# First attention of a two-block layer: exp stored as one 32-bit integer, split by bit position

## The chip, the cores and the metric

One Trainium2 chip, one of its cores. The metric is device microseconds from the first to the last instruction of the kernel on that core; three runs of the kernel before gave 1972.41, 1973.88 and 1975.55 us (median 1973.88). All engines are named as the profile names them: PE (matmuls; PEld is its weight load, which overlaps them), ACT (ScalarE), DVE (VectorE), POOL (GpSimd) and SP (the queue that issues DMAs).

## The reference, cut to what matters

The program is two gated blocks on 2048 tokens of 128 features. The change lies in the attention of the first block: 16 heads of 64 features, softmax over all 2048 keys.

```python
Q = (x @ Wq.T + bq).reshape(B, N, H, HD)      # N = 2048, H = 16, HD = 64
K = (x @ Wk.T + bk).reshape(B, N, H, HD)
V = (x @ Wv.T + bv).reshape(B, N, H, HD)
scores = jnp.einsum('bnhd,bmhd->bhnm', Q, K)
scores = scores * (SCALE * adaptive_scale)[None, :, None, None] / TEMP
w = jax.nn.softmax(scores, axis=-1)
attn = jnp.einsum('bhnm,bmhd->bnhd', w, V).reshape(B, N, H * HD)
y = x + (attn @ Wo.T + bo)
```

## The kernel before, in words

The kernel is written engine by engine, with semaphores set by hand. In `attention_of_first_block` a **step** k (0 to 63 within a head) is one tile of 128 keys against one block of 512 queries: 4 query blocks times 16 key tiles. 16 heads of 64 steps make 1024 steps. Two steps make a **group**.

- Scores. PE makes 128x512 scores in two matmuls (lines 890 and 891; the second one also subtracts the row maximum) into one of three PSUM banks. Before it writes bank k % 3 it waits for the exp of step k-3.
- Exp. ACT writes `prob` as f32 into one of five buffers (line 979), after the value matmuls of step k-5.
- Low part. `prob_high` is `prob` read as bf16 at its upper half, in place. `lower` (line 742) writes `prob_low = prob - prob_high` as fp16, a `tensor_tensor` with two SBUF inputs. It runs on POOL for 12 of 16 key tiles and on DVE for tiles 2, 6, 10 and 14 (`ON_VECTOR`). Each of the two has its own semaphore.
- Values. `pv` (lines 841, 843, 844) runs three steps late, at the end of a group: for each of 4 query tiles, `prob_high` against the upper fp16 part of the values with a column of ones, `prob_high` against their lower part, and `prob_low` against the upper part. That is 12 matmuls with 64 or 65 columns per step, all of them with a fresh weight load.
- Preparation of the next head, in the same steps: projections at steps 0 to 3 (PE 901, ACT 970, DVE 1048 and 1050, then DMAs), 64 **row maxima** from step 8 on (PE 916 makes 128x512 scores into one of two PSUM banks, DVE 1071 reduces them), one per step and two at steps 12, 16, 20, 24, 28, 32, 40, 44, 48 and 56, and at step 8 a DVE copy of the next head's values into `v_head` (line 1087). The last head has no such work.
- Ends of blocks: DVE 1031 and 1034 at steps 3, 19, 35 and 51; jobs T, W and N (transposes, the output projection with DVE 1041, the maxima's row) at fixed steps.

The order on DVE within a step is written out by hand: projection, job, maxima, copy of values, then `lower` of the step before, then the end of a block. An instruction waits in that order, so a `lower` that waits for its exp or for a port holds the maxima behind it, and PE's line 916 waits for the maxima of two units before:

```python
ge(pe, max_taken, x.g * MU + (u - 1))
pe.matmul(bank(M_BANK + u % 2), q_row[nxt][0:HD + 1, nt * P:(nt + 1) * P],
          blk(k_stack[nxt], mb)[0:HD + 1, :], start=True, stop=True).then_inc(max_mm, 1)
```

`run` writes heads 0, 1, 14 and 15 out as straight code and runs heads 2 to 13 as six passes of a loop over pairs of heads, on every engine. Ahead of head 0 a stage of the same shape makes the values (ACT 989 and 990, POOL 1016) and head 0's preparation.

Of the kernel before, what the change touches and what calls it, by code (L numbers as in the profile page):

```python
# [6 lines left out]

# [1 line left out]

# [4 lines left out]
F32R = mybir.dt.float32r  # L16
BF16 = mybir.dt.bfloat16
F16 = mybir.dt.float16
ALU = mybir.AluOpType
ACT = mybir.ActivationFunctionType  # L20
AX_X = mybir.AxisListType.X
# [4 lines left out]
NT = N // P  # L26
# [3 lines left out]
H = 16  # L30
HD = 64
VW = 2 * HD + 1
E0 = 8
FT0 = 4
E1 = 9
# [51 lines left out]
def ge(eng, sem, value):  # L87

    if isinstance(value, Count):
        value = value.value() if isinstance(value.i, int) else base(eng, sem, value) + value.plus  # L90
    if not (isinstance(value, int) and value <= 0):
        eng.wait_ge(sem, value)
# [490 lines left out]
W_BANK = 7  # L583
MU = NT * NB

ON_VECTOR = (2, 6, 10, 14)
NV = len(ON_VECTOR)


PROJ_AT = {0: 0, 1: 1, 2: 2, 3: 3}  # L590


# [28 lines left out]
def before(k, n):  # L621


    return k - n + 1 if k >= n else next(j + 1 for j in range(-1, -STEPS, -1) if (j + STEPS) % n == k)


def lower_on_vector(mt):
    return mt in ON_VECTOR


def lower_count(k, on_vector):

    full, part = divmod(k, NT)
    n = sum(lower_on_vector(m) == on_vector for m in range(part))
    return full * (NV if on_vector else NT - NV) + n


def attention_of_first_block(nc, K):

    ps, ident, xnT, yT = K.ps, K.ident, K.xnT, K.yT  # L640
# [2 lines left out]
    with ExitStack() as ctx:  # L643
# [2 lines left out]
        two = lambda n, w, dt=F32: [sb(f"{n}{s}", w, dt) for s in range(2)]  # L646
        q_stack, k_stack = two("q_stack", N, F32R), two("k_stack", N, F32R)
        q_row, k_low = two("q_row", N, F32R), two("k_low", N, F32R)
        v_head = two("v_head", NT * VW, F16)
        w_kq = two("w_kq", P)  # L650
        head_cols = two("head_cols", 2)
        kq_cols = two("kq_cols", 2)
# [2 lines left out]
        kq32 = two("kq32_", BLK)  # L655
        maxima, top = sb("maxima", MU), sb("top", NT)
        row = ctx.enter_context(nc.sbuf_tensor("minus_max", [NT // 2, 2 * P], F32R))
        prob, prob_low = sb("prob", PBUF * BLK), sb("prob_low", PBUF * BLK, F16)
        o_rz = two("o_rz", TPB)
        ctxt = sb("contexts", NT * P)  # L660
        ctxT = sb("contextsT", BLK)
        prob_high = prob[:, :].bitcast(BF16).rearrange("p (n two) -> p n two", two=2)[:, :, 1]
        O = ps[:, O_BANK:O_BANK + 2, 0:TPB * OW].rearrange("p b (j w) -> p b j w", w=OW)

        wv, v_bias, all_ones = ctxt[:, 0:H * HD], q_row[1][:, H * HD:2 * H * HD], q_row[1][:, 0:P]
        v_bias_low, v32 = k_stack[1][0:1, 0:H * HD], prob
        bv = ctxt[0:1, H * HD:2 * H * HD]
        v_loaded, v_bias_step, v_bias_ready = (sem(f"v_{n}") for n in ("loaded", "bias_step", "bias_ready"))  # L670
        v_mm, v_high, v_low, y_started = (sem(n) for n in ("v_mm", "v_high", "v_low", "y_started"))

        constants_set = sem("constants_set")
        V_BIAS_SET, ZEROS_SET, K_ONES_SET, V_ONES_SET = 2, 3, 5, 6
        w_loaded = [sem(f"qk_w_loaded{s}") for s in range(2)]
        wo_loaded = sem("wo_loaded")
        row_sent = [sem(f"row_sent{n}") for n in range(2)]
# [4 lines left out]
        job_ready, job_done = sem("job_ready"), sem("job_done")  # L682
        rounded, split = sem("kq_rounded"), sem("kq_split")
        max_mm, max_taken, top_ready = sem("max_mm"), sem("max_taken"), sem("top_ready")
        v_moved = sem("v_moved")
        scored, exp_done, low_pool, low_vector, pv_done = (
            sem(n) for n in ("scored", "exp_done", "low_pool", "low_vector", "pv_done"))
        o_rz_ready, ctx_ready = sem("o_rz_ready"), sem("ctx_ready")
        block = ctx.enter_context(nc.Block())

# [33 lines left out]
        def run(eng, body):  # L724
# [8 lines left out]
            BASES.clear()  # L733
            body(Half(H // 2 - 1, 0))
            body(Half(H // 2 - 1, 1, prep=False))

        def lower(eng, x, k, done):

            ge(eng, exp_done, x.h * STEPS + (k + 1))

            ge(eng, pv_done, x.h * STEPS + before(k, PBUF))
            eng.tensor_tensor(blk(prob_low, k % PBUF), blk(prob, k % PBUF), blk(prob_high, k % PBUF),  # L742
                              ALU.subtract).then_inc(done, 1)

        def value(u, first):

# [74 lines left out]
        def _(pe):  # L821
            def pv(x, k):

                own = k >= 0
                h, s, k = (x.h, x.s, k) if own else (x.h - 1, 1 - x.s, k + STEPS)
                nb, mt = divmod(k, NT)
                if lower_on_vector(mt):
                    ge(pe, low_vector, h * (NB * NV) + lower_count(k + 1, True))
                else:
                    ge(pe, low_pool, h * (NB * (NT - NV)) + lower_count(k + 1, False))  # L830
                if mt == 0:

                    ge(pe, ctx_ready, h * NB + (nb - 1))
                    if nb == 0:
                        ge(pe, v_moved, h + 1)
                at = k % PBUF * BLK
                buf = lambda t, j: t[:, at + j * P:at + (j + 1) * P]
                v = v_head[s][:, mt * VW:(mt + 1) * VW]
                for j in range(TPB):
                    o = O[:, nb % 2, j, :]  # L840
                    pe.matmul(o, buf(prob_high, j), v[:, 0:OW], start=(mt == 0 and j == 0), stop=False,  # L841
                              skip_group_check=True)
                    pe.matmul(o[:, 0:HD], buf(prob_high, j), v[:, OW:VW], start=False, stop=False, skip_group_check=True)  # L843
                    mm = pe.matmul(o, buf(prob_low, j), v[:, 0:OW], start=False, stop=(mt == NT - 1),  # L844
                                   skip_group_check=True)
                mm.then_inc(pv_done, 1)

# [102 lines left out]
        @block.scalar  # L950
        def _(act):
            def job(x, k):
                kind, n = x.jobs[k]
                if kind == "W":
                    return
                ge(act, job_ready, x.job(k) + 1)
                nxt = 1 - x.s
                if kind == "N":
                    ge(act, row_sent[n], x.g * 16)
                    act.activation(row[:, n * P:(n + 1) * P], ps[0:NT // 2, W_BANK, 0:P], ACT.Copy,  # L960
                                   scale=-1.0).then_inc(job_done, 1)
                else:
                    act.activation(ctxT[:, :], bank(W_BANK), ACT.Copy).then_inc(job_done, 1)

            def projection(x, n):
                nxt = 1 - x.s
                ge(act, proj_ready, x.g * NB + (n + 1))
                ge(act, cols_step, x.g * 2 + 2)
                ge(act, split, x.g * NB + (n - 1))
                act.activation(kq32[n % 2][:, :], bank(M_BANK + n % 2), ACT.Identity, bias=kq_cols[nxt][:, 1:2],  # L970
                               scale=kq_cols[nxt][:, 0:1]).then_inc(proj_done, 1)

            def body(x):
                for k in range(STEPS):
                    if x.main:
                        ge(act, scored, x.h * STEPS + (k + 1))

                        ge(act, pv_done, x.h * STEPS + before(k, PBUF))
                        act.activation(blk(prob, k % PBUF), bank(k % SB), ACT.Exp).then_inc(exp_done, 1)  # L979
                    if k in x.jobs:  # L980
                        job(x, k)
                    if x.prep and k in PROJ_AT:
                        projection(x, PROJ_AT[k])
                    if not x.main and k in VALUES_AT:
                        u = VALUES_AT[k]
                        act.wait_ge(v_mm, u + 1)

                        ge(act, v_low, u - PBUF + 1)
                        act.activation(blk(v32, u % PBUF), bank(u % SB), ACT.Copy)
                        act.activation(value(u, 0), by_head(bank(u % SB)), ACT.Copy).then_inc(v_high, 1)  # L990
                if not x.main:
                    act.wait_ge(v_low, VALUE_UNITS)

            run(act, body)
            for k in TURN[0]:
                job(tail(), k)

        @block.gpsimd
        def _(pool):
# [7 lines left out]
                pool.memset(k_low[s][HD:HD + 1, :].bitcast(F32), 1.0).then_inc(constants_set, 1)  # L1007

            pool.wait_ge(constants_set, K_ONES_SET)
            pool.memset(values[:, :, :, HD], 1.0).then_inc(constants_set, 1)  # L1010

            def body(x):
                if not x.main:
                    for u in range(VALUE_UNITS):
                        pool.wait_ge(v_high, u + 1)
                        pool.tensor_tensor(value(u, HD + 1), by_head(blk(v32, u % PBUF)), value(u, 0),
                                           ALU.subtract).then_inc(v_low, 1)
                if x.main:
                    for k in range(STEPS):
                        if not lower_on_vector(k % NT):  # L1020
                            lower(pool, x, k, low_pool)

            run(pool, body)

        @block.vector
        def _(dve):
# [25 lines left out]
            def body(x):  # L1052
                nxt = 1 - x.s
                for k in range(STEPS):
# [12 lines left out]
                    if x.prep:  # L1067
# [9 lines left out]
                        if k == (8 if x.main else STEPS - 1):  # L1077
# [3 lines left out]
                            else:  # L1081
# [2 lines left out]
                                dve.wait_ge(v_low, VALUE_UNITS)  # L1084
                                dve.wait_ge(y_started, 1)
                            head = (x.h + 1).value()
                            dve.tensor_copy(v_head[nxt][:, :].rearrange("p (t w) -> p t w", w=VW),
                                            values[:, :, head, :]).then_inc(v_moved, 1)
                    if x.main and lower_on_vector((k - 1) % NT):
                        lower(dve, x, k - 1, low_vector)  # L1090
                    if x.main and k % NT == LAG:
                        if k >= NT:
                            contexts(x.h, x.s, k // NT - 1)
# [515 lines left out]
```

## Time and profile before

| | |
|---|---|
| median of three runs | 1973.88 us (1972.41 to 1975.55) |
| the profiled execution: span | 1973.7 us |
| PE busy | 1797.3 us, 91% |
| PE weight loads busy | 1337.1 us, 68% |
| DVE busy | 1483.2 us, 75% |
| POOL busy | 1190.1 us, 60% |
| ACT busy | 1040.5 us, 53% |
| heads 0 to 15 of the first attention | from 376 to 1680 us of the span, 1304 us |

The profile has no time outside its span; the span is 0.2 us under the median. A busy share is modelled from the matmuls' ends, which overlap the next matmul's start, so that a PE that waits a little can still show as busy; the distance from one matmul's start to the next of the same line tells more. A wait is put down to the engine whose semaphore came last.

### The profile page before, as it was taken

How to read it: one execution, taken by the hardware profiler on the slowest of the kernel's cores; microseconds unless marked ns; L12 is line 12 of the kernel's file. 1: busy time of each engine (PE TensorE's matmuls, PEld its weight loads, DVE VectorE, ACT ScalarE, POOL GpSimd, SP SyncE). 2: the span in 40 equal slices, each digit the busy share in tenths (PEclk: the TensorE clock that was granted, in tenths of full speed). 3: DMA queues.
4: the chain of work that ended last, by engine and by line, in shares of the span. 5: the costliest groups of instructions: out<-in, count | busy, mean ns of one | idle time of the engine just before them, and what ended most of it. 6: DMA issues, size and time to landing. Idle time of an engine off the chain costs nothing. (4 is left out here: it accounts for less than half of the span.)

```text
span 1973.7 us, 50059 instructions
## 1 busy us (share of the span) xinstructions
PE 1797.3 (91%) x17669; PEld 1337.1 (68%) x17669; DVE 1483.2 (75%) x2424; ACT 1040.5 (53%) x1824; POOL 1190.1 (60%) x991
## 2 busy tenths in 40 slices
PE   4788977899999999999999999999999999498998
PEld 2566653567777767767776776776777677255886
DVE  5588886788888868868877886886888872653787
ACT  2477764545455445544544544454554456266554
POOL 0255534656567657757765775775776668022997
PEclk7799998999999999999999999999999999689999
DMA  1111102202022020210202102020120200101221
GB/s 56 55 65 65 53 1 58 45 2 46 2 47 45 4 48 2 46 30 21 46 3 48 32 17 48 2 46 9 42 46 2 46 2 2 34 0 53 88 88 51
DMA packets 36999, 68.91 MB, mean 35 GB/s; under 512 B 8570, under 2 KB 21506, under 8 KB 32515
## 3 DMA queue, kind: packets, MB, share of 16 engines
q1 hardware_dynamic: 36756, 65.64, 13.0%
q8 instruction: 156, 2.56, 0.5%
q14 instruction: 87, 0.71, 0.1%
HBM read 30.61 MB, written 1.19 MB: 16 GB/s over the span
## 5 line engine op out<-in xcount | busy, mean ns | idle before, releaser
L742 POOL TENSOR_TENSOR prob_low<-prob 128x512 f16<-128x512 f32 x768 | 879.3, 1160 | 425.6 <-ACT prob L979 399.5
L979 ACT ACTIVATE prob<-ps 128x512 f32<-128x512 f32 x1024 | 604.3, 598 | 628.8 <-PE ps L891 562.7
L1071 DVE TENSOR_REDUCE maxima<-ps 128x1 f32<-128x512 f32 x1024 | 685.6, 687 | 185.8 <-PE ps L916 182.2
L890 PE MATMUL ps<-q_stack,k_stack 128*128 128x512 f32 x1024 | 455.0, 444 | 18.2 <-issue 17.6
L916 PE MATMUL ps<-k_stack,q_row 65*128 65x512 f32 x1024 | 439.1, 433 | 30.2 <-DVE maxima L1071 29.3
L841 PEld LDWEIGHTS ps<-v_head,prob 128*128 128x128 bf16 x4096 | 375.4, 97 | 115.2 <-issue 61.8
L841 PE MATMUL ps<-v_head,prob 128*128 128x65 f16 x4096 | 435.2, 194 | 1.8 <-DVE prob_low L742 1.5
L843 PE MATMUL ps<-v_head,prob 128*128 128x64 f16 x4096 | 430.8, 195 | 0.0
L844 PE MATMUL ps<-v_head,prob_low 128*128 128x65 f16 x4096 | 429.1, 192 | 0.0
L891 PE MATMUL ps<-q_row,k_low 65*128 65x512 f32 x1024 | 407.4, 398 | 0.0
L843 PEld LDWEIGHTS ps<-v_head,prob 128*128 128x128 bf16 x4096 | 381.8, 98 | 10.9 <-issue 10.6
L844 PEld LDWEIGHTS ps<-v_head,prob_low 128*128 128x128 f16 x4096 | 381.3, 99 | 0.0
L916 PEld LDWEIGHTS ps<-k_stack,q_row 65*128 65x128 f32 x1024 | 193.5, 189 | 126.5 <-DVE maxima L1071 78.4
L742 DVE TENSOR_TENSOR prob_low<-prob 128x512 f16<-128x512 f32 x256 | 234.4, 916 | 54.3 <-ACT prob L979 54.3
L890 PEld LDWEIGHTS ps<-q_stack,k_stack 128*128 128x128 f32 x1024 | 194.5, 190 | 55.6 <-issue 29.7
L891 PEld LDWEIGHTS ps<-q_row,k_low 65*128 65x128 f32 x1024 | 196.8, 192 | 38.1 <-issue 9.6
L488 POOL TENSOR_TENSOR f_hidden<-f_hidden,f_weight 128x512 f32<-128x512 f32 x64 | 98.0, 1536 | 122.0 <-ACT f_hidden L470 122.0
L1525 POOL TENSOR_TENSOR f_product<-f_product,f_weight 128x512 f32<-128x512 f32 x72 | 121.4, 1710 | 53.1 <-DMA f_weight<-combine 41.2
L526 DVE TENSOR_TENSOR f_hidden_lo<-f_hidden,f_hidden_hi 128x512 fp32r<-128x512 f32 x128 | 130.3, 1057 | 0.0
L470 ACT ACTIVATE f_hidden<-ps,f_b 128x512 f32<-128x512 f32 x128 | 88.0, 689 | 42.1 <-PE ps L401 33.0
L901 PE MATMUL ps<-xnT,w_kq 128*128 128x512 f32 x128 | 75.9, 681 | 21.7 <-DMA head_cols<-in_a_cols 18.6
L461 ACT ACTIVATE f_hidden_hi<-f_hidden 128x512 fp32r<-128x512 f32 x128 | 79.9, 625 | 10.3 <-POOL f_hidden L488 10.3
(232 smaller groups left out, 2151.2 us busy)
## 6 DMA issues: line engine op xcount, KB each, us to landing
f_weight<-combine SPq DMA_DIRECT2D x17, 1024.0 KB, 4.7
q_row<-k_stack SPq DMA_DIRECT2D x64, 128.0 KB, 2.3
k_stack<-k_stack SPq DMA_DIRECT2D x64, 128.0 KB, 2.3
k_low<-q_stack SPq DMA_DIRECT2D x16, 512.0 KB, 4.4
q_stack<-q_row SPq DMA_DIRECT2D x16, 512.0 KB, 4.4
f_w_raw<-in_f_w SPq DMA_DIRECT2D x16, 256.0 KB, 2.8
f_w_raw<-in_f_w SPq DMA_DIRECT2D x27, 128.0 KB, 2.1
x_in<-in_x SPq DMA_DIRECT2D x4, 256.0 KB, 3.8
```

The source lines that it names most:

```text
L488: eng.tensor_tensor(blk(hr, k % SLOTS), blk(hr, k % SLOTS), blk(cb[half], k // FT0), ALU.mult).then_inc(weighted[k % 2], 1)
L526: dve.tensor_tensor(blk(h_lo, k), blk(hr, k), blk(h_hi, k).bitcast(F32), ALU.subtract).then_inc(h_low, 1)
L742: eng.tensor_tensor(blk(prob_low, k % PBUF), blk(prob, k % PBUF), blk(prob_high, k % PBUF), ALU.subtract).then_inc(done, 1)
L841: pe.matmul(o, buf(prob_high, j), v[:, 0:OW], start=(mt == 0 and j == 0), stop=False, skip_group_check=True)
L843: pe.matmul(o[:, 0:HD], buf(prob_high, j), v[:, OW:VW], start=False, stop=False, skip_group_check=True)
L844: mm = pe.matmul(o, buf(prob_low, j), v[:, 0:OW], start=False, stop=(mt == NT - 1), skip_group_check=True)
L890: pe.matmul(bank(k % SB), k_stack[cur][:, m], blk(q_stack[cur], nb), start=True, stop=False)
L891: pe.matmul(bank(k % SB), k_low[cur][0:HD + 1, m], blk(q_row[cur], nb)[0:HD + 1, :], start=False, stop=True).then_inc(scored, 1)
L916: pe.matmul(bank(M_BANK + u % 2), q_row[nxt][0:HD + 1, nt * P:(nt + 1) * P], blk(k_stack[nxt], mb)[0:HD + 1, :], start=True, stop=True).th ...
L979: act.activation(blk(prob, k % PBUF), bank(k % SB), ACT.Exp).then_inc(exp_done, 1)
L1071: dve.reduce_max(maxima[:, at:at + 1], bank(M_BANK + u % 2), AX_X).then_inc(max_taken, 1)
L1525: pool.tensor_tensor(blk(hu, k), blk(hu, k), blk(cb[s], b), ALU.mult).then_inc(h_ready, 1)
```

## The change

Exp gets a bias of ln(2^25) from a [128, 1] tile and writes a 32-bit integer. Its upper half, read as fp16 in place, is the high part; its lower half is read as a 16-bit unsigned integer, multiplied by 2^-24 and written as fp16 by one `tensor_scalar` on POOL, for all 16 key tiles. Values and the column of ones are scaled by 2^5, and a second copy of the upper part of the values, scaled by 2^-16, stands against the low part. `lower` and its split between POOL and DVE go away, with one semaphore for the low part in place of two. POOL's part is written out for all 16 heads rather than looped. The DVE copy of a head's values is followed by a wait on itself and a second DVE operation that makes the scaled copy, and the first `pv` of a head waits for that one.

```diff
-        prob, prob_low = sb("prob", PBUF * BLK), sb("prob_low", PBUF * BLK, F16)
+        prob, prob_low = sb("prob", PBUF * BLK, I32), sb("prob_low", PBUF * BLK, F16)
+        exponent = sb("exponent", 1)
-        prob_high = prob[:, :].bitcast(BF16).rearrange("p (n two) -> p n two", two=2)[:, :, 1]
+        prob_high = prob[:, :].bitcast(F16).rearrange("p (n two) -> p n two", two=2)[:, :, 1]
+        prob_rest = prob[:, :].bitcast(U16).rearrange("p (n two) -> p n two", two=2)[:, :, 0]
...
-                if lower_on_vector(mt):
-                    ge(pe, low_vector, h * (NB * NV) + lower_count(k + 1, True))
-                else:
-                    ge(pe, low_pool, h * (NB * (NT - NV)) + lower_count(k + 1, False))
+                ge(pe, low_done, h * STEPS + (k + 1))
...
-                        ge(pe, v_moved, h + 1)
+                        ge(pe, v_scaled, h + 1)
...
+                v_rest = v_small[s][:, mt * OW:(mt + 1) * OW]
...
-                    mm = pe.matmul(o, buf(prob_low, j), v[:, 0:OW], start=False, stop=(mt == NT - 1),
+                    mm = pe.matmul(o, buf(prob_low, j), v_rest, start=False, stop=(mt == NT - 1),
...
-                        act.activation(blk(prob, k % PBUF), bank(k % SB), ACT.Exp).then_inc(exp_done, 1)
+                        act.activation(blk(prob, k % PBUF), bank(k % SB), ACT.Exp, bias=exponent[:, :]).then_inc(exp_done, 1)
...
-                        act.activation(blk(v32, u % PBUF), bank(u % SB), ACT.Copy)
-                        act.activation(value(u, 0), by_head(bank(u % SB)), ACT.Copy).then_inc(v_high, 1)
+                        act.activation(blk(v32, u % PBUF), bank(u % SB), ACT.Copy, scale=V_SCALE)
+                        act.activation(value(u, 0), by_head(bank(u % SB)), ACT.Copy, scale=V_SCALE).then_inc(v_high, 1)
...
-                        if not lower_on_vector(k % NT):
-                            lower(pool, x, k, low_pool)
-
-            run(pool, body)
+                        ge(pool, exp_done, x.h * STEPS + (k + 1))
+                        ge(pool, pv_done, x.h * STEPS + before(k, PBUF))
+                        pool.tensor_scalar(blk(prob_low, k % PBUF), blk(prob_rest, k % PBUF), P_LOW, None,
+                                           ALU.mult).then_inc(low_done, 1)
+
+            body(Half(0, 1, main=False))
+            for h in range(H):
+                body(Half(h // 2, h % 2, prep=h < H - 1))
...
-                            dve.tensor_copy(v_head[nxt][:, :].rearrange("p (t w) -> p t w", w=VW),
-                                            values[:, :, head, :]).then_inc(v_moved, 1)
-                    if x.main and lower_on_vector((k - 1) % NT):
-                        lower(dve, x, k - 1, low_vector)
+                            by_tile = v_head[nxt][:, :].rearrange("p (t w) -> p t w", w=VW)
+                            dve.tensor_copy(by_tile, values[:, :, head, :]).then_inc(v_moved, 1)
+                            ge(dve, v_moved, x.g + 1)
+                            dve.tensor_scalar(v_small[nxt][:, :].rearrange("p (t w) -> p t w", w=OW), by_tile[:, :, 0:OW],
+                                              V_LOW_SCALE, None, ALU.mult).then_inc(v_scaled, 1)
```

## Rows read from the trace of the kernel before

**Rows 1.** Stretches (heads 2, 14, 15): length, busy PE, PEld, DVE, ACT, POOL, clock, DMA.

```profile
543.40:622.40 79.00, 77.76 (x982) 59.87 (x978) 63.86 (x103) 41.26 (x72) 56.04 (x48) 1.00 0.14 30
...
1533.90:1618.60 84.70, 79.68 (x977) 59.69 (x977) 71.55 (x103) 41.35 (x71) 50.74 (x49) 1.00 0.13 28
1618.60:1680.00 61.40, 61.39 (x938) 48.43 (x938) 17.43 (x28) 36.89 (x67) 52.14 (x49) 1.00 0.01 2
```

**Rows 2.** Who waited for whom from 376 to 1680 us, PE, then its weight loads.

```profile
PE ps L916 <- DVE maxima L1071: 24.8, 62, 1.1
PE ps L890 <- issue: 17.6, 5, 3.7
PE ps L841 <- DVE prob_low L742: 1.5, 1, 1.5
...
PEld ps L916 <- DVE maxima L1071: 66.6, 141, 1.0
```

**Rows 3.** Timeline of PE: start and length of matmuls, in heads 4, 7 and 14.

```profile
740.94 0.40 PE L890 MATMUL ps<-q_stack,k_stack 128*128 128x512 f32 x1
...
743.11 0.48 PE L890 MATMUL ps<-q_stack,k_stack 128*128 128x512 f32 x1
...
1009.28 0.40 PE L890 MATMUL ps<-q_stack,k_stack 128*128 128x512 f32 x1
...
1012.25 0.48 PE L890 MATMUL ps<-q_stack,k_stack 128*128 128x512 f32 x1
...
1567.46 0.40 PE L890 MATMUL ps<-q_stack,k_stack 128*128 128x512 f32 x1
...
1570.36 0.48 PE L890 MATMUL ps<-q_stack,k_stack 128*128 128x512 f32 x1
```

**Rows 4.** Timeline of DVE and POOL in the same group of head 14, then of head 4.

```profile
1567.20 1.42 DVE L742 TENSOR_TENSOR prob_low<-prob 128x512 f16<-128x512 f32 x1
...
1567.03 1.04 POOL L742 TENSOR_TENSOR prob_low<-prob 128x512 f16<-128x512 f32 x1 [2.26 <-ACT prob L979]
...
740.68 0.68 DVE L742 TENSOR_TENSOR prob_low<-prob 128x512 f16<-128x512 f32 x1
...
740.68 1.58 POOL L742 TENSOR_TENSOR prob_low<-prob 128x512 f16<-128x512 f32 x1 [1.49 <-ACT prob L979]
```

**Rows 5.** Line 742 alone: duration ns min/median/max, first and last start.

```profile
L742 POOL TENSOR_TENSOR prob_low<-prob x768: 1034/1042/1593, 376.7 to 1679.4; 128x512 f16<-128x512 f32 x192
L742 DVE TENSOR_TENSOR prob_low<-prob x256: 679/684/1528, 381.7 to 1678.8; 128x512 f16<-128x512 f32 x128
```

**Rows 6.** POOL's groups by line and shape: busy, mean ns, idle before.

```profile
L488 POOL TENSOR_TENSOR f_hidden<-f_hidden,f_weight 128x512 f32<-128x512 f32 x64 | 98.0, 1536 | 122.0 <-ACT f_hidden L470 122.0
...
L1290 POOL TENSOR_TENSOR f_x_lo<-xn1T,f_x_hi 128x512 fp32r<-128x512 f32 x4 | 5.1, 1268 | 0.3
...
L1288 POOL CAST f_x_hi<-xn1T 128x512 fp32r<-128x512 f32 x4 | 2.4, 612 | 0.0
```

**Rows 7.** Timeline of PE in head 15: two groups without maxima.

```profile
1662.97 0.48 PE L890 MATMUL ps<-q_stack,k_stack 128*128 128x512 f32 x1
...
1664.74 0.48 PE L890 MATMUL ps<-q_stack,k_stack 128*128 128x512 f32 x1
```

**Rows 8.** ACT's groups by line and shape: exp, and a bias read from a tile.

```profile
L979 ACT ACTIVATE prob<-ps 128x512 f32<-128x512 f32 x1024 | 604.3, 598 | 628.8 <-PE ps L891 562.7 <-PE ps L844 28.5
L470 ACT ACTIVATE f_hidden<-ps,f_b 128x512 f32<-128x512 f32 x128 | 88.0, 689 | 42.1 <-PE ps L401 33.0 <-DMA f_weight<-combine 7.3 <-issue 0.8
```

**Rows 9.** DVE's groups by line and shape: maxima and copy of values.

```profile
L1071 DVE TENSOR_REDUCE maxima<-ps 128x1 f32<-128x512 f32 x1024 | 685.6, 687 | 185.8 <-PE ps L916 182.2
...
L1087 DVE COPY v_head<-values 128x2064 f16 x12 | 11.2, 933 | 0.0
```

**Rows 10.** Weight loads by line: bf16 at every second element, fp16 dense.

```profile
L841 PEld LDWEIGHTS ps<-v_head,prob 128*128 128x128 bf16 x4096 | 375.4, 97 | 115.2 <-issue 61.8 <-POOL prob_low L742 40.5 <-DVE prob_low L742 1.6
...
L844 PEld LDWEIGHTS ps<-v_head,prob_low 128*128 128x128 f16 x4096 | 381.3, 99 | 0.0
```

More of the change, by code:

```diff
@@ L10 @@
+import math
 from contextlib import ExitStack
@@ L18 @@
 F16 = mybir.dt.float16
+I32, U16 = mybir.dt.int32, mybir.dt.uint16
 ALU = mybir.AluOpType
@@ L32 @@
 VW = 2 * HD + 1
+P_ONE = 2.0 ** 25
+P_LOW = 2.0 ** -24
+V_SCALE = 2.0 ** 5
+V_LOW_SCALE = 2.0 ** -16
 E0 = 8
@@ L584 @@
 MU = NT * NB
-ON_VECTOR = (2, 6, 10, 14)
-NV = len(ON_VECTOR)
 PROJ_AT = {0: 0, 1: 1, 2: 2, 3: 3}
@@ L624, in before @@
     return k - n + 1 if k >= n else next(j + 1 for j in range(-1, -STEPS, -1) if (j + STEPS) % n == k)
[L627 to L635, printed above, removed]
 def attention_of_first_block(nc, K):
@@ L648, in attention_of_first_block @@
         q_row, k_low = two("q_row", N, F32R), two("k_low", N, F32R)
-        v_head = two("v_head", NT * VW, F16)
+        v_head, v_small = two("v_head", NT * VW, F16), two("v_small", NT * OW, F16)
         w_kq = two("w_kq", P)
@@ L661, in attention_of_first_block @@
         ctxT = sb("contextsT", BLK)
-        prob_high = prob[:, :].bitcast(BF16).rearrange("p (n two) -> p n two", two=2)[:, :, 1]
+        prob_high = prob[:, :].bitcast(F16).rearrange("p (n two) -> p n two", two=2)[:, :, 1]
+        prob_rest = prob[:, :].bitcast(U16).rearrange("p (n two) -> p n two", two=2)[:, :, 0]
         O = ps[:, O_BANK:O_BANK + 2, 0:TPB * OW].rearrange("p b (j w) -> p b j w", w=OW)
         wv, v_bias, all_ones = ctxt[:, 0:H * HD], q_row[1][:, H * HD:2 * H * HD], q_row[1][:, 0:P]
-        v_bias_low, v32 = k_stack[1][0:1, 0:H * HD], prob
+        v_bias_low, v32 = k_stack[1][0:1, 0:H * HD], prob[:, :].bitcast(F32)
         bv = ctxt[0:1, H * HD:2 * H * HD]
@@ L673, in attention_of_first_block @@
         constants_set = sem("constants_set")
-        V_BIAS_SET, ZEROS_SET, K_ONES_SET, V_ONES_SET = 2, 3, 5, 6
+        V_BIAS_SET, ZEROS_SET, K_ONES_SET, V_ONES_SET, EXPONENT_SET = 2, 3, 5, 6, 7
         w_loaded = [sem(f"qk_w_loaded{s}") for s in range(2)]
@@ L684, in attention_of_first_block @@
         max_mm, max_taken, top_ready = sem("max_mm"), sem("max_taken"), sem("top_ready")
-        v_moved = sem("v_moved")
-        scored, exp_done, low_pool, low_vector, pv_done = (
-            sem(n) for n in ("scored", "exp_done", "low_pool", "low_vector", "pv_done"))
+        v_moved, v_scaled = sem("v_moved"), sem("v_scaled")
+        scored, exp_done, low_done, pv_done = (sem(n) for n in ("scored", "exp_done", "low_done", "pv_done"))
         o_rz_ready, ctx_ready = sem("o_rz_ready"), sem("ctx_ready")
@@ L735, in run @@
             body(Half(H // 2 - 1, 1, prep=False))
[L737 to L743, printed above, removed]
         def value(u, first):
@@ L988, in body @@
                         ge(act, v_low, u - PBUF + 1)
-                        act.activation(blk(v32, u % PBUF), bank(u % SB), ACT.Copy)
-                        act.activation(value(u, 0), by_head(bank(u % SB)), ACT.Copy).then_inc(v_high, 1)
+                        act.activation(blk(v32, u % PBUF), bank(u % SB), ACT.Copy, scale=V_SCALE)
+                        act.activation(value(u, 0), by_head(bank(u % SB)), ACT.Copy, scale=V_SCALE).then_inc(v_high, 1)
                 if not x.main:
+                    act.wait_ge(constants_set, EXPONENT_SET)
                     act.wait_ge(v_low, VALUE_UNITS)
@@ L1009, in _ @@
             pool.wait_ge(constants_set, K_ONES_SET)
-            pool.memset(values[:, :, :, HD], 1.0).then_inc(constants_set, 1)
+            pool.memset(values[:, :, :, HD], V_SCALE).then_inc(constants_set, 1)
+            pool.wait_ge(constants_set, V_ONES_SET)
+            pool.memset(exponent[:, :], math.log(P_ONE)).then_inc(constants_set, 1)
             def body(x):
```

## The prediction

> **What bounds the kernel now.** The page's shares (PE 91%, DVE 75%, POOL 60%) are means over unlike stages, so I cut the span first. The change touches heads 0 to 15, 1304 us of the 1973.7, or 1304 / 1024 = 1.273 us a step. In a head with maxima PE shows as busy for 77.76 of 79.00 us, or 79.68 of 84.70 [rows 1]: it is the bound, and the question is how much of its time is waiting. The waits say that its matmuls stood still for 24.8 us (62 times) for DVE's maxima and its weight loads for 66.6 us; the low part itself stopped it for 1.5 us [rows 2]. The first figure is too low, because a matmul's modelled end hides part of a wait, and the second too high, because a weight load can wait behind a running matmul.
>
> So I read PE's timeline, from one start of line 890 to the next but one, which is a group. With two row maxima and nothing in the way a group takes 743.11 - 740.94 = 2.17 us; the same group in head 14 takes 1570.36 - 1567.46 = 2.90, and the one at step 44 in head 7 takes 1012.25 - 1009.28 = 2.97 [rows 3]. Heads 0 to 14 have 150 groups that begin at one of the ten steps with a doubled maximum. 79 of them take 2.16 to 2.19 us; above that floor (a T job's 0.44 us taken off in seven of them) all 150 lie 41.9 us in sum: 20.4 in heads 0, 1 and 14, and 21.5 in the twelve looped heads, 1.8 each. The 41.9 lies between the two figures of the waits.
>
> What makes these waits is DVE's `lower`. Where POOL has begun first (1567.03 against 1567.20) DVE's takes 1.42 us and three maxima queue up behind it; where both begin at once (740.68) DVE wins with 0.68 and POOL takes 1.58 [rows 4]. Alone the operation takes 679 ns on DVE and 1034 on POOL, and up to 1528 and 1593 otherwise [rows 5]: the two engines hold each other up, and PE pays through the maxima.
>
> **The change, part by part.**
> *DVE's 256 `lower` go.* 16 per head, 234 us of DVE. What is left on DVE in a group is two or three maxima at 687 ns [rows 9] and at most one other operation of about 0.6 us: 2.0 us against 2.17, or 2.7 against about 2.5 with three, which the two banks smooth out. So the maxima keep up and I credit the whole 41.9 us. Head 0 also loses the 1.5 us in which PE waited for DVE's low part [rows 2]. Together 43.4.
>
> *POOL does all 1024.* No row shows this operation. Below it lies the one-input conversion of the same size, 612 ns; above it the two-input operations, 1034 ns [rows 5], 1268 and, beside a busy DVE, 1536 [rows 6]. Cheaper than 612 would change nothing in what follows. It has one input, as the row of 612, so I take 0.65 us and keep 0.61 to 1.54. What matters is three thresholds. Head 15 has no maxima and its groups take 1664.74 - 1662.97 = 1.77 us [rows 7], so up to 0.88 us POOL is hidden everywhere. At 1.04 head 15 is POOL's: 64 x 1.04 = 66.6 us against 61.4 [rows 1]. Above about 1.25 the whole stage is. At 0.65 POOL works 42 us in a head of about 80: no cost. Its code written out rather than looped costs nothing as long as it has this slack; heads 0, 1, 14 and 15 are written out already.
>
> *Exp reads its bias from a tile.* 689 against 598 ns [rows 8], 91 ns each, 94 us of ACT. The int32 output has no row; I take nothing for it, and 0.2 us would do no harm. Two exps take 1.38 us of the shortest group's 1.77 [rows 7], and scores are made three steps ahead of the values, so PE's own work hides it. Without that cover, in head 15 at worst, 32 x 0.18 = 6 us.
>
> *PE.* The number of matmuls and loads stays. fp16 weights at every second element have no row; bf16 ones there take 97 ns and dense fp16 ones 99 [rows 10], so nothing, within 2 ns x 8192 loads = 16 us either way if none of it overlapped. The wait for one semaphore in place of two costs nothing.
>
> *The second copy of the values.* One more DVE operation at step 8 of heads 0 to 14 (and one ahead of head 0, behind which little waits). 16 x 65 = 1040 elements in the layout of line 1087, whose 2064 take 933 ns [rows 9]: 1040 / 2064 x 0.933 = 0.47 us, plus about 0.13 for the wait on the first copy, 0.6. At the maxima's pace, one element at a time, it would be 1040 / 512 x 0.687 = 1.4. I take 0.6, the nearest row by layout. Queued behind it on DVE are the yT addition (even heads) and the maxima of steps 9 to 11, and PE waits for those: in even heads the group at step 10 is already up to 0.4 us late. So I count it in full: 15 x 0.6 = 9 us (7 to 21).
>
> *Values scaled, memset of the exponent.* The copies of lines 989 and 990 get an immediate scale, and the memset runs ahead of the stage: nothing, and at most 64 x 0.09 = 6 us if the scale cost what a bias from a tile costs.
>
> Sum: 43.4 - 9 = 34 us off. 1973.9 - 34 = **1940 us**, on the median, which the profiled span meets within 0.2.
>
> **The rivals.**
> *POOL at the price of two inputs (1.04 us).* For it: a 16-bit integer source and two conversions may cost what a second input costs. Head 15 then loses 66.6 - 61.4 = 5 us, and in the others 2.08 of each 2.17 us leaves no room where DVE still takes the port (conversions and subtractions in steps 1 to 4, the copies): I put 0.6 us a head on it, about one clash of the kind seen above, 9 us. 1940 + 14 = 1954.
>
> *POOL becomes the bound (slower).* The place is line 742's successor on POOL, which every `pv` waits for; it decides from 1304 / 1024 = 1.27 us per operation. Integer input done in several passes would do that. Priced at the 1536 ns of line 488 [rows 6]: 1024 x 1.536 = 1573 against 1304, 269 us more: 2243 us. Against it: the operations on POOL of this size lie at 612 to 1268 when DVE leaves it alone. The Trainium skill, GPSIMD Engine Reference, introduction, says that GpSimd is the wrong choice for ordinary elementwise arithmetic, VectorE being roughly twice as fast. By that ratio on 684 ns the operation would take 1.37 us, and the sum would be an estimate of 1024 x 1.37 = 1403, about 2070 us. The trace has the ratio for one operation at 1034 / 679 = 1.5 [rows 5].
>
> *No change: the second copy eats the gain.* If it runs at 1.4 us and also waits out a POOL operation, about 2.2 us a head, 33 us go back, 1973.9 - 43.4 + 33 = 1963; and if the 0.8 us at step 44 stay in 15 heads for another reason, 12 more: 1975. For it: step 8 is the fullest spot of DVE's list. Against: the layout's row is 0.933 for twice the elements.
>
> *The change doesn't do what it says:* if DVE's `lower` were not what the maxima wait for, the floor of 2.17 would not appear in 79 groups of the same program; I give it no chance of its own.
>
> **How the numbers follow.** Forecast 0.66, POOL at two-input price 0.12, no change 0.08, POOL the bound 0.14. The range takes in the first three: below, the second copy hidden and the late groups at step 10 of seven even heads healed as well, 1973.9 - 43.4 - 3 = 1927; above, 1975. The forecast's own range is 1927 to 1952 (second copy at 7 to 21 us). A measurement of this kernel can tell about 0.2%, 4 us, from no change. Faster: the first two and a little of the third, 0.78; same 0.07; slower the last and a little of the third, 0.15.
>
> **What the profile after would show.** Right: POOL's low part at 0.6 to 0.9 us x1024; no line 742 on DVE, DVE about 230 us less busy; exp at 0.69; PE's waits for the maxima down from 24.8 to below 10, all of them near steps 8 to 12; groups at step 24 and 44 at 2.17 in heads 4, 7 and 14 alike; head 15 at 61 us. Wrong: PE's weight loads of the low part waiting for POOL with groups at twice POOL's duration (POOL bound); line 916 still waiting at step 44 or 24 (DVE was not the cause); waits of PE for exp; groups at step 10 over 4 us (second copy mispriced).

## The result, and the profile after

The changed kernel takes 2202.51 us (median of four runs, 2201.19 to 2203.94) against 1973.29 us before in the same runs: 1.1144 times, 95% interval 1.1118 to 1.1171. That is 229 us slower, where 34 us faster had been forecast. The profiled execution has a span of 2200.3 us. Below, the page's costliest groups that answer to [rows 5, 8, 9, 10] (busy us, mean ns of one, idle time before it and who ended it):

```profile
L1007 POOL TENSOR_SCALAR prob_low<-prob 128x512 f16<-128x512 uint16 x1024 | 1504.7, 1501 | 28.3 <-ACT prob L961 28.3
L961 ACT ACTIVATE prob<-ps,exponent 128x512 int32<-128x512 f32 x1024 | 696.3, 687 | 765.8 <-PE ps L873 732.6
L1060 DVE TENSOR_REDUCE maxima<-ps 128x1 f32<-128x512 f32 x1024 | 704.9, 691 | 504.9 <-PE ps L898 499.1
...
L823 PEld LDWEIGHTS ps<-v_head,prob 128*128 128x128 f16 x4096 | 372.6, 97 | 375.4 <-POOL prob_low L1007 248.6
...
L826 PEld LDWEIGHTS ps<-v_small,prob_low 128*128 128x128 f16 x4096 | 385.3, 99 | 0.0
```

The first row settles what binds: POOL's new operation takes 1.50 us in the mean and POOL waits 28 us in all for its input. In the page of before, POOL waited 425.6 us ahead of its low part. Of the 28 us, 26 lie at the start of heads 4, 6, 8, 10 and 12, where the loop's later passes begin; PE has five waits there, 18.4 us, for which the profile shows no releaser (`issue`), as it had before (17.6, [rows 2]). The durations, min/median/max, from the view of that line:

```profile
L1007 POOL TENSOR_SCALAR prob_low<-prob x1024: 1479/1487/1779, 375.7 to 1905.2; 128x512 f16<-128x512 uint16 x171
```

The stretches of heads 2, 14 and 15 (compare [rows 1]; columns as there) show POOL busy from end to end, 93.80 of 93.80 us, and PE idle for 12 us in a head, 26 in the last one. All three now have nearly one length, though head 15 has no maxima: the length is POOL's. (Heads 3 to 12, which hold the waits at the passes' starts, take 95 to 98 us.)

```profile
560.20:654.00 93.80, 81.51 (x978) 61.29 (x977) 55.21 (x87) 46.94 (x71) 93.80 (x65) 1.00 0.12 26
1715.70:1809.50 93.80, 81.49 (x979) 61.23 (x977) 55.00 (x85) 47.00 (x71) 93.80 (x65) 1.00 0.11 25
1809.50:1903.00 93.50, 67.64 (x920) 49.59 (x916) 4.49 (x11) 42.52 (x67) 93.50 (x65) 1.00 0.01 1
```

PE's waits from 372 to 1910 us (compare [rows 2]): the waits for the maxima have fallen, from 24.8 to 7.8 us, and a wait that was not there has come. Since PE is now slowed by POOL, the first of these does not yet show that VectorE was the cause; the next run does.

```profile
PE ps L823 <- POOL prob_low L1007: 191.0, 406, 0.9
PE ps L872 <- issue: 18.4, 5, 3.9
PE ps L898 <- DVE maxima L1060: 7.8, 7, 1.1
```

In the timeline POOL runs five operations in 7.31 us without a gap, 1.46 us apart, and two groups of PE take 794.91 - 789.08 = 5.83 us, four of POOL's steps:

```profile
788.30 7.31 POOL L1007 TENSOR_SCALAR prob_low<-prob 128x512 f16<-128x512 uint16 x5
```

PE's timeline over the same stretch, first scores of three groups of head 4:

```profile
789.08 0.40 PE L872 MATMUL ps<-q_stack,k_stack 128*128 128x512 f32 x1
...
791.68 0.48 PE L872 MATMUL ps<-q_stack,k_stack 128*128 128x512 f32 x1
...
794.91 0.40 PE L872 MATMUL ps<-q_stack,k_stack 128*128 128x512 f32 x1
```

From the first scores of head 0 to the last of head 15 it is 1528 us after and 1304 before, 224 of the 229. So two questions were left: is POOL's operation all that went wrong, and why does it cost 1.49 us?

### The profile page after: what moved, and what is told of

The parts are those of the page before. It is cut to its first block and busy times, and to the rows that moved or that the text cites. A ratio compares the mean times of both kernels' runs of the same rounds, so it can differ in the third digit from the quotient of the medians.

```text
span 2200.3 us, 49313 instructions
## 1 busy us (share of the span) xinstructions
PE 1850.4 (84%) x17669; PEld 1360.2 (62%) x17669; DVE 1302.2 (59%) x2184; ACT 1131.1 (51%) x1824; POOL 1816.5 (83%) x1248
## 5 line engine op out<-in xcount | busy, mean ns | idle before, releaser
L1007 POOL TENSOR_SCALAR prob_low<-prob 128x512 f16<-128x512 uint16 x1024 | 1504.7, 1501 | 28.3 <-ACT prob L961 28.3
L961 ACT ACTIVATE prob<-ps,exponent 128x512 int32<-128x512 f32 x1024 | 696.3, 687 | 765.8 <-PE ps L873 732.6
L1060 DVE TENSOR_REDUCE maxima<-ps 128x1 f32<-128x512 f32 x1024 | 704.9, 691 | 504.9 <-PE ps L898 499.1
L823 PE MATMUL ps<-v_head,prob 128*128 128x65 f16 x4096 | 482.7, 196 | 192.2 <-POOL prob_low L1007 191.0
L823 PEld LDWEIGHTS ps<-v_head,prob 128*128 128x128 f16 x4096 | 372.6, 97 | 375.4 <-POOL prob_low L1007 248.6
L825 PE MATMUL ps<-v_head,prob 128*128 128x64 f16 x4096 | 475.0, 195 | 0.0
L826 PE MATMUL ps<-v_small,prob_low 128*128 128x65 f16 x4096 | 471.0, 192 | 0.0
L872 PE MATMUL ps<-q_stack,k_stack 128*128 128x512 f32 x1024 | 454.9, 444 | 19.0 <-issue 18.4
L898 PE MATMUL ps<-k_stack,q_row 65*128 65x512 f32 x1024 | 430.0, 424 | 12.4 <-DVE maxima L1060 12.4
L825 PEld LDWEIGHTS ps<-v_head,prob 128*128 128x128 f16 x4096 | 385.6, 98 | 10.8 <-issue 10.7
L826 PEld LDWEIGHTS ps<-v_small,prob_low 128*128 128x128 f16 x4096 | 385.3, 99 | 0.0
L1037 DVE CAST k_stack<-kq 128x512 fp32r<-128x512 f32 x64 | 37.7, 589 | 100.1 <-ACT kq L952 98.7
```

Source lines behind the costliest of these rows:

```text
L826: mm = pe.matmul(o, buf(prob_low, j), v_rest, start=False, stop=(mt == NT - 1), skip_group_check=True)
L872: pe.matmul(bank(k % SB), k_stack[cur][:, m], blk(q_stack[cur], nb), start=True, stop=False)
L961: act.activation(blk(prob, k % PBUF), bank(k % SB), ACT.Exp, bias=exponent[:, :]).then_inc(exp_done, 1)
L1007: pool.tensor_scalar(blk(prob_low, k % PBUF), blk(prob_rest, k % PBUF), P_LOW, None, ALU.mult).then_inc(low_done, 1)
L1060: dve.reduce_max(maxima[:, at:at + 1], bank(M_BANK + u % 2), AX_X).then_inc(max_taken, 1)
```

## The experiments

All times are medians; ratios are to the kernel before on the same chip.

| run | what differs | us | ratio, 95% interval |
|---|---|---|---|
| e2_half | POOL converts half the columns | 1930.94 | 0.9789, 0.9772 to 0.9805 |
| e1_split | VectorE takes 4 of 16 key tiles | 1962.59 | 0.9951, 0.9934 to 0.9967 |
| e3_dense | dense 16-bit input | 2207.66 | one run |
| e4_f16in | fp16 input | 2203.29 | one run |
| f1_forms | four operations in turn | 1990.65 | one run |
| g1_copy | plain conversion | 1938.95 | 0.9814, 0.9793 to 0.9834 |
| e6_all_pool_sub | the old subtraction, all on POOL | 1936.92 | 0.9813, 0.9789 to 0.9836 |
| h1_second_later | g1, second copy at step 37 | 1923.97 | 0.9738, 0.9725 to 0.9751 |
| h2_sub_copy_later | e6, copy at step 37 | 1926.71 | 0.9753, 0.9739 to 0.9766 |
| h3_both_later | g1, copies at steps 37 and 53 | 1921.18 | 0.9726, 0.9713 to 0.9740 |

**Is POOL's duration all of it?** Half the work for POOL, the other half of the low part left at zero, everything else as changed:

```diff
-                        pool.tensor_scalar(blk(prob_low, k % PBUF), blk(prob_rest, k % PBUF), P_LOW, None,
+                        part = lambda a: a[:, 0:BLK // 2]
+                        pool.tensor_scalar(part(blk(prob_low, k % PBUF)), part(blk(prob_rest, k % PBUF)), P_LOW, None,
```

> GpSimd's operation converts 256 of the 512 columns of every step (the other half of the low part is left at zero); all else is the changed kernel. Theory: the duration of that operation is the only thing that binds; from 1487 ns with some 180 ns of fixed part it falls to about 0.84 us, under half of a group of the last head, and the time to what was forecast, 1940 us (1927 to 1955). Rival: another part of the change (second copy of the values, exp's bias, code written out) holds the kernel up as well; then it stays above 1974 us.

Measured: 1930.94 us, inside the first theory's range. The view of the operation's line:

```profile
L1010 POOL TENSOR_SCALAR prob_low<-prob x1024: 841/848/1401, 378.3 to 1635.7; 128x256 f16<-128x256 uint16 x171
```

PE's timeline, the group that begins at step 24 in head 14, which took 2.90 us before [rows 3]:

```profile
1514.43 0.40 PE L872 MATMUL ps<-q_stack,k_stack 128*128 128x512 f32 x1
...
1516.58 0.48 PE L872 MATMUL ps<-q_stack,k_stack 128*128 128x512 f32 x1
```

The group takes 2.15 us, the floor. The stretch from head 0 to head 15 is 1259 us, 45 less than before, with exp's bias, the integer, the fp16 weights, the code written out and the second copy all in it. PE's waits for the maxima are 4.1 us in this run. So POOL's duration is the whole loss, and the first half of the forecast (VectorE's share held up the maxima) holds.

**VectorE helps again.** The new operation on VectorE for tiles 2, 6, 10 and 14 (`lower` here is a helper that makes the multiplication, not the old subtraction):

```diff
+ON_VECTOR = (2, 6, 10, 14)
...
-                        ge(pool, exp_done, x.h * STEPS + (k + 1))
+                        if not lower_on_vector(k % NT):
+                            lower(pool, x, k, low_done)
...
+                    if x.main and lower_on_vector((k - 1) % NT):
+                        lower(dve, x, k - 1, low_vector)
```

> The changed kernel with the new operation on VectorE for key tiles 2, 6, 10 and 14, in the place and order of before; GpSimd keeps 48 of 64 steps. Theory: GpSimd needs 48 x 1.46 = 70 us in a head of about 80, so TensorE binds again: 1940 to 1975 us, VectorE's operation 0.45 to 0.75 us. Rival (other parts cost): above 2000 us. Rival (the shared port is lost to clashes, as before the change): GpSimd's operation well above 1.55 us in the mean, 1980 to 2050 us.

Measured: 1962.59 us, in the theory's range. The view of the operation's line, on both engines:

```profile
L749 POOL TENSOR_SCALAR prob_low<-prob x768: 1482/1489/2123, 375.5 to 1665.1; 128x512 f16<-128x512 uint16 x192
L749 DVE TENSOR_SCALAR prob_low<-prob x256: 415/427/882, 379.7 to 1663.7; 128x512 f16<-128x512 uint16 x128
```

In the median VectorE does in 427 ns what takes POOL 1489, a ratio of 3.5. The means are 526 and 1547, just under the 1.55 us that the rival of clashes named: the two engines still hold each other up in part. The time is 32 us above the run with half the columns. Head 15, where POOL still binds with 48 steps (many of its groups take 2.80 us in place of 1.77), makes 11 of them. The other 20 are spread over heads 0 to 14. Over the whole stretch PE waits 12 us for POOL and its weight loads 26 for the maxima; no run separates the shares.

**Why 1.49 us: the step or the type?** Two runs change the input alone, first to adjacent integers, then to fp16:

```diff
-                        pool.tensor_scalar(blk(prob_low, k % PBUF), blk(prob_rest, k % PBUF), P_LOW, None,
+                        dense = blk(prob, k % PBUF).bitcast(U16)[:, 0:BLK]
+                        pool.tensor_scalar(blk(prob_low, k % PBUF), dense, P_LOW, None,
```

> GpSimd reads 512 adjacent 16-bit integers in place of every second one (so the low part is of other numbers); all else is the changed kernel. If the step of four bytes makes the operation dear, it falls to 0.6 to 1.1 us and the time below 1965 us. If the integer type or the operation itself does, it stays at 1.45 to 1.5 us and 2200 us.

```diff
-                        pool.tensor_scalar(blk(prob_low, k % PBUF), blk(prob_rest, k % PBUF), P_LOW, None,
+                        pool.tensor_scalar(blk(prob_low, k % PBUF), blk(prob_high, k % PBUF), P_LOW, None,
```

> GpSimd reads the upper half of each integer as fp16, as TensorE does, in place of the lower half as a 16-bit integer (so the low part is of other numbers); same step, same operation, same output. If the integer type makes it dear, the operation falls to 0.6 to 1.1 us and the time below 1965 us. If not, it stays at 1.45 to 1.5 us and 2200 us.

Neither matters: 1485 ns in the median both times, 2207.66 and 2203.29 us. The view of the line, first with adjacent integers:

```profile
L1008 POOL TENSOR_SCALAR prob_low<-prob x1024: 1479/1485/1777, 380.0 to 1909.6; 128x512 f16<-128x512 uint16 x171
```

and with fp16:

```profile
L1007 POOL TENSOR_SCALAR prob_low<-prob x1024: 1478/1485/1767, 376.9 to 1905.2; 128x512 f16<-128x512 f16 x171
```

**Then the operation.** Four of them in turn, by the step modulo four:

```diff
+                        if k % 4 == 0:
+                            made = pool.tensor_copy(low, blk(prob_top, at))
+                        elif k % 4 == 1:
+                            made = pool.tensor_scalar(low, blk(prob[:, :].bitcast(F32), at), P_LOW, None, ALU.mult)
+                        elif k % 4 == 2:
+                            made = pool.tensor_scalar(low.bitcast(BF16), blk(prob_rest, at), P_LOW, None, ALU.mult)
+                        else:
+                            made = pool.tensor_scalar(low, blk(prob_top, at), P_ONE * 2.0 ** -16, None, ALU.add)
```

> GpSimd's operation is another one at every fourth step, so that one profile prices four: (0) plain conversion of 16-bit integers to fp16, no arithmetic; (1) multiplication of 512 dense f32 to fp16; (2) multiplication as in the change, to bf16; (3) addition in place of multiplication. The low part is of other numbers. Since neither the step nor the integer type was the cause: if arithmetic with a constant is what costs on this engine, (0) takes 0.6 to 0.7 us like the f32 conversion of the kernel before (612 ns) and (1) to (3) about 1.48. If the fp16 output costs, (2) alone is cheap; if multiplication, (3) alone; if 16-bit input of any kind, (1) alone.

POOL's groups by line and shape in that run:

```profile
L1016 POOL TENSOR_SCALAR prob_low<-prob 128x512 f16<-128x512 uint16 x256 | 384.7, 1503 | 4.5 <-ACT prob L962 4.5
L1014 POOL TENSOR_SCALAR prob_low<-prob 128x512 bf16<-128x512 uint16 x256 | 384.7, 1503 | 0.0
L1012 POOL TENSOR_SCALAR prob_low<-prob 128x512 f16<-128x512 f32 x256 | 381.3, 1490 | 23.5 <-ACT prob L962 23.5
L1010 POOL CAST prob_low<-prob 128x512 f16<-128x512 uint16 x256 | 158.6, 620 | 16.5 <-ACT prob L962 16.5
```

A plain conversion from 16-bit integers takes 620 ns, as the f32 one of before did (612, [rows 6]); a multiplication or an addition with a constant takes 1.49 to 1.50 us, whatever goes in or out. It is dearer than the old subtraction of two tensors (1034 ns, [rows 5]), so it is not arithmetic as such that costs, but this kind of it, one tensor with a constant (`tensor_scalar`). Why it is dearer on POOL than a `tensor_tensor`, no run shows.

**The same kernel without the arithmetic.** The factor moves into the second copy of the values, and both operands of that matmul become bf16:

```diff
-V_LOW_SCALE = 2.0 ** -16
+V_LOW_SCALE = 2.0 ** -16 * P_LOW
...
-                        pool.tensor_scalar(blk(prob_low, k % PBUF), blk(prob_rest, k % PBUF), P_LOW, None,
-                                           ALU.mult).then_inc(low_done, 1)
+                        pool.tensor_copy(blk(prob_low, k % PBUF), blk(prob_rest, k % PBUF)).then_inc(low_done, 1)
```

> The changed kernel with a plain conversion of the lower half to bf16 in place of the multiplication; the factor 2^-24 goes into the second copy of the values, which becomes bf16. If arithmetic is what costs, GpSimd takes 0.6 to 0.7 us a step, TensorE binds, and the time is that of the run with half the columns, 1925 to 1935 us. If the integer source or the 16-bit output costs, 1.48 us and 2200 us.

The view of POOL's line:

```profile
L1007 POOL CAST prob_low<-prob x1024: 610/616/1064, 378.2 to 1646.9; 128x512 bf16<-128x512 uint16 x171
```

The price is as expected and the time, 1938.95 us, is 4 us above the expected range, though far from 2200. It is 8 us above the run with half the columns; in the traces the groups at step 10 of the heads take 6 us more in sum than in that run, and those at step 0 take 5 more. The copies at step 8 are looked at below.

**The old subtraction on POOL alone.** This undoes all of the change but the move off VectorE:

```diff
-ON_VECTOR = (2, 6, 10, 14)
+ON_VECTOR = ()
```

> The kernel before with its own subtraction on GpSimd for all 16 key tiles and none on VectorE; no integer, no second copy, exp as before. Theory (VectorE's share of the low part held up the maxima, and what the changed kernel lost is the price of its GpSimd operation alone): GpSimd at 1.04 to 1.15 us needs 67 to 74 us of a head, the waits for the maxima go, the last head becomes GpSimd's (some 5 us more): 1940 to 1955 us. Rival (moving all steps to GpSimd is itself the loss, by the engine's order or the shared port): above 1974 us.

The view of POOL's line:

```profile
L742 POOL TENSOR_TENSOR prob_low<-prob x1024: 1032/1039/1578, 374.8 to 1639.2; 128x512 f16<-128x512 f32 x171
```

1936.92 us, 3 us under the expected range: with VectorE out of the way the median is 1039 ns, and POOL has room in the heads with maxima. In head 15 it binds: most groups take 2.00 us in place of 1.77, 3 us in all where 5 were expected. Moving all steps to POOL is not the loss; by itself it is worth 1.9% (1.6 to 2.1). That is as much as the kernel with the integer and the plain conversion gains (1938.95): the gain comes from taking `lower` off VectorE, and the integer is not needed for it.

**The copies at step 8.** In the run with the plain conversion the timeline of VectorE around step 8 of head 7 reads:

```profile
948.63 1.15 DVE L1076 COPY v_head<-values 128x2064 f16 x1
949.82 0.72 DVE L1078 TENSOR_SCALAR v_small<-v_head 128x1040 bf16<-128x1040 f16 x1
950.47 1.96 DVE L1059 TENSOR_REDUCE maxima<-ps 128x1 f32<-128x512 f32 x3
```

POOL's timeline has two conversions beside the copies, until 950.26:

```profile
948.62 1.64 POOL L1007 CAST prob_low<-prob 128x512 bf16<-128x512 uint16 x2 [0.57 <-ACT prob L961]
```

And PE's shows the first scores of the groups at steps 10 and 12:

```profile
949.28 0.48 PE L872 MATMUL ps<-q_stack,k_stack 128*128 128x512 f32 x1
...
952.60 0.40 PE L872 MATMUL ps<-q_stack,k_stack 128*128 128x512 f32 x1
```

Two copies in a row, and three maxima queued behind them; the group takes 3.32 us, where the same group took 2.57 before the change. VectorE's copies and POOL's two conversions overlap. The first conversion, which began just before the first copy, keeps its 0.62 us; the second takes 0.94, and the copies take 1.15 and 0.72 (the shortest in this run are 0.70 and 0.44). To price the second copy it was moved to step 37 in this kernel:

```diff
-                            ge(dve, v_moved, x.g + 1)
-                            dve.tensor_scalar(v_small[nxt][:, :].rearrange("p (t w) -> p t w", w=OW), by_tile[:, :, 0:OW],
-                                              V_LOW_SCALE, None, ALU.mult).then_inc(v_scaled, 1)
+                        if k == (37 if x.main else STEPS - 1):
+                            by_tile = v_head[nxt][:, :].rearrange("p (t w) -> p t w", w=VW)
+                            ge(dve, v_moved, x.g + 1)
+                            dve.tensor_scalar(v_small[nxt][:, :].rearrange("p (t w) -> p t w", w=OW), by_tile[:, :, 0:OW],
+                                              V_LOW_SCALE, None, ALU.mult).then_inc(v_scaled, 1)
```

> The kernel with the plain conversion, its second copy of the values moved from step 8 to step 37 of a head (the first copy stays at step 8). In the kernel with the plain conversion the groups at step 10 take 3.60 us (even heads) and 3.31 (odd) against 2.95 and 2.58 in the kernel before. Theory (the second copy, queued ahead of the maxima, costs about 0.7 us a head there and nothing where VectorE has room): those groups fall to at most 2.95 and 2.6, no other group grows, 1925 to 1932 us. Rival (the operation costs its time wherever it stands, or the group's length has another cause): 1936 to 1941 us.

1923.97 us, 1 us under the theory's range and 15 under the kernel with both at step 8. The groups at step 10 fall to 2.71 and 2.55 us, 12 us in sum, 0.8 a head, near the 0.7 expected. The rest, 3 to 4 us, lies at steps 62 and 0, the ends and starts of heads, and its cause is open. The second copy's median at step 8 is 727 ns; at step 37 the view of its line has:

```profile
L1080 DVE TENSOR_SCALAR v_small<-v_head x16: 429/429/815, 375.1 to 1538.4; 128x1040 bf16<-128x1040 f16 x16
```

The copy of a head's values itself was then moved, first in the kernel with the old subtraction on POOL alone:

```diff
-                        if k == (8 if x.main else STEPS - 1):
+                        if k == (37 if x.main else STEPS - 1):
```

> The kernel before with its subtraction on GpSimd alone, and the copy of a head's values moved from step 8 to step 37. Theory: its groups at step 10 (3.56 us in even heads, 2.76 in odd ones) fall to 2.55 to 2.6, 14 to 15 of them, so that 8 us go: 1927 to 1931 us, the same as the kernels with the integer. Rival (the projections' end, not the copy, makes those groups long): 1935 to 1940 us.

1926.71 us, 10 less than with the copy at step 8 where 8 were expected; the groups at step 10 fall to 2.55 us. With the plain conversion, the first copy at step 37 in this way and the second at step 53:

> The kernel with the plain conversion, the first copy at step 37 and the second at step 53. Theory: every group at the floor seen before, 12 to 14 us under the same kernel with both at step 8: 1924 to 1929 us. Rival (the copies cost wherever they stand): 1934 us and more.

1921.18 us, the fastest of all and 3 us under the theory's range: 18 us less than with both at step 8, not 12 to 14. The groups at step 10 take 2.54 us in even and odd heads, 13 us less in sum, and the list of PE's waits no longer names the maxima; the other 5 us lie at step 0, again without a cause shown. It takes 2.7% less than the kernel before and 12.8% less than the changed one. Against the old subtraction with its copy moved (1926.71) it is 5 us less, 3 of them in head 15: so much is left for the integer.

## Why the prediction was wrong

- **What bounds the kernel before.** Right. The floor of 2.17 us, the 41.9 us above it and VectorE's `lower` as their cause were borne out by e2_half (45 us less in the stretch from head 0 to head 15) and by e6_all_pool_sub, where nothing changes but that (39 less; 143 of the 150 groups with a doubled maximum take at most 2.19 us, as against 79).
- **POOL does all 1024: the step that failed.** "It has one input, as the row of 612, so I take 0.65 us" was wrong by 0.84 us, and "no cost" became 229 us. The rows were sorted by the number of inputs; the runs sort them by what is done: 0.6 us for a conversion, 1.03 to 1.27 for two tensors subtracted [rows 5, 6], 1.48 to 1.50 for one tensor with a constant. (Why the last is the dearest stays open.) The row of 612 was a conversion, the operation an arithmetic one, and no row of the kernel before showed that kind on POOL. The thresholds (0.88 for the last head, about 1.25 for the stage) agree with the runs: at 0.85 us POOL is hidden everywhere (e2_half), at 1.04 it binds in head 15 alone (e6_all_pool_sub), and at 1.28, the mean of the four operations of f1_forms, the stage is 46 us longer than with the plain conversion. The bounds, 0.61 to 1.54, held too; but the range of the time left out the upper one, though 0.14 had been put on it.
- **The rival that came true.** POOL as the bound, priced at 1536 ns: 2243 us. By the measured 1487 its own sum gives 1973.9 + 1024 x 1.487 - 1304 = 2193; with POOL's busy time and its waits, 1504.7 + 28.3 = 1533, it gives 2203; measured 2202.5. The place and the path were right. Its reason, integer input in several passes, is refuted: fp16 and f32 cost the same. The Trainium skill, GPSIMD Engine Reference, introduction, has VectorE roughly twice as fast, by which 2070 had been estimated. For this very operation the two engines stand at 427 and 1489 ns, 3.5 times, and the measurement decides. The Trainium skill, GPSIMD Engine Reference, section 4.1, calls one-input operations on GpSimd roughly line-rate. The f32 conversion of the kernel before comes nearer to that, 612 ns on GpSimd against a median of 427 on VectorE (line 1048), 1.4 times; the operation with a constant is far from it, and there too the measurement decides.
- **Exp.** Right: 687 ns against the 689 taken, nothing for the integer output, hidden by PE (e2_half's head 15 still has groups of 1.77 us).
- **PE's loads.** Right: 97 and 99 ns.
- **The second copy.** The mechanism was right, queued ahead of the maxima, and the cost within the 7 to 21 that was kept: moved away it gives 15 us back, 12 of them at step 10, against the 9 forecast. The operation alone is 429 ns, near the 0.47 taken; beside POOL it took 727. No row given showed the 0.13 us for the wait on the first copy: the second one starts 0.04 us after the first has ended (948.63 + 1.15 to 949.82).
- **The scaled values and the memset.** No cost seen: the first scores of head 0 start at 371.95 us, 1.9 earlier than before, and at 371.7 to 376.2 in the other runs.

With an operation at the price taken for POOL the rest of the sum holds: 1940 us was forecast, and 1938.95 was measured for the kernel that has a conversion in place of the multiplication. In its trace the groups with a doubled maximum take 44.5 us less than before (41.9 was credited), and those at step 10 take 9.7 more (9 was forecast), since without the second copy, which costs 12.1 there, they would be 2.4 faster than before. The sum had left these 2.4 out (only the lower end of the range had 3 for them), so that 9.7 falls so near 9 is in part luck.

## What to carry to other kernels

A row prices an operation only if it does the same kind of work on the same engine; the number of inputs isn't the kind. Where the whole sum hangs on one operation that no row shows, and its upper bound crosses the point at which it binds, the range must reach across that point, or the chance be split. And a constant factor can often be moved to an operand that is made once (here into the copy of the values), which turned 229 us of loss into 37 us of gain (1938.95 against 1975.52 in the same rounds). And an alternative that needs less is worth a run: the old subtraction, moved to POOL alone, gains as much.

## What was not expected of the hardware

On GpSimd, multiplying or adding a constant to 128x512 elements takes 1.48 to 1.50 us, more than subtracting the bf16 half of 128x512 f32 values from them (1.03 to 1.04) and 2.4 times a conversion (0.60 to 0.62). With 256 columns it takes 0.848, from which an estimate is 2.50 ns an element, (1.487 - 0.848) / 256, and about 0.21 us fixed. The input types (uint16, fp16, f32), output types (fp16, bf16) and steps (2 and 4 bytes) that were run change it by 1% at most. And the second copy, a one-input VectorE operation of 429 ns, took 727 at step 8, where GpSimd's one-input conversions (616 ns, up to 1064) overlap it: such operations of the two engines hold each other up too, as the two-input ones had. The run with it at step 37 shows which one loses. In two heads a conversion began 0.09 us earlier, and the copy took 812 and 815 ns; in six a conversion began 0.01 us earlier, and the copy kept its 429 to 431 while the conversion took 910.
